# Attention: the negated row maximum in one accumulating product on the scores, and the epsilon of the key norm as a column of the squares

**Profile.** One profiled execution on the slowest core, in us unless ns is written; L12 is line 12 of the kernel. 1 busy time (PEld: TensorE's weight loads), 2 busy tenths in 40 slices (PEclk: granted clock), 3 DMA queues, 4 the chain that ended last, 5 costly groups with the idle time before them and its releaser, 6 DMA issues.

```text
span 459.0 us, 6252 instructions; the slowest of 8 cores (450.2 to 459.0 us)
## 1 busy us (share of the span) xinstructions
PE 381.2 (83%) x2236; PEld 314.6 (69%) x2236; DVE 336.1 (73%) x502; ACT 255.8 (56%) x398; POOL 274.7 (60%) x171
## 2 busy tenths in 40 slices
PE   5687677776756988989898988989898889499997
PEld 1224555554543968778697977979887679399995
DVE  2689999999987354578678778687787576954353
ACT  3437477777771344555667567686757547143510
POOL 1455399998923178884556756877772346345440
PEclk9776789999986999999999999999999989788887
DMA  8929500000002355420264222212310003333301
GB/s 193 305 95 271 166 0 0 2 0 1 0 1 91 114 182 165 147 79 27 63 236 159 96 69 68 89 52 71 114 71 0 2 17 122 137 139 137 139 1 46
DMA packets 9104, 42.09 MB, mean 92 GB/s; under 512 B 976, under 2 KB 1104, under 8 KB 7408
## 3 DMA queue, kind: packets, MB, share of 16 engines
q1 hardware_dynamic: 9072, 41.68, 28.0%
HBM read 41.12 MB, written 0.56 MB: 91 GB/s over the span
## 4 chain that ended last, share of the span: by engine, by line
DVE 37%; PE 33%; issue 11%; ACT 8%; POOL 7%; DMA 3%; SPq 1%; DVEq 0%; ACTq 0%; POOLq 0%
PE bank L368 12%; DVE state L1037 11%; PE bank L1666 8%; POOL f_w L510 4%; ACT f_w L639 3%; DMA f_raw<-ffn_w 3%; POOL f_raw L504 3%; DVE c_kms L1109 2%; PE bank L1476 2%; DVE c_max L1181 2%; DVE c_pT L1123 2%; DVE c_kss L1105 2%; PE bank L1525 2%; DVE c_nmax L1186 2%; PE bank L1582 2%
## 5 line engine op out<-in xcount | busy, mean ns | idle before, releaser
L547 POOL TENSOR_TENSOR drive<-du,Brow 128x1024 f32<-128x1024 f32 x30 | 69.7, 2355 | 9.7 <-DVE drive L1030 7.7
L1037 DVE TENSOR_TENSOR_SCAN state<-bank,drive 128x512 f32<-128x512 f32 x64 | 73.1, 1194 | 0.0
L587 POOL TENSOR_TENSOR e_w<-e_raw,e_w 128x2048 fp32r<-128x2048 f32 (+1 forms) x9 | 40.9, 4539 | 34.7 <-ACT e_w L853 34.7
L1666 PEld LDWEIGHTS bank<-e_xT,e_w 128*128 128x128 f32 x384 | 50.9, 211 | 0.8 <-issue 0.3
L1666 PE MATMUL bank<-e_xT,e_w 128*128 128x256 f32 x384 | 51.5, 298 | 0.0
L701 ACT ACTIVATE bank<-delta,aneg 128x512 f32<-128x512 f32 x64 | 44.0, 689 | 12.6 <-DVE state L1037 11.0
L396 POOL TENSOR_TENSOR c_w<-c_raw,c_w 128x1024 fp32r<-128x1024 f32 (+1 forms) x24 | 48.8, 2034 | 0.0
L582 POOL TENSOR_SCALAR c_p<-c_p,c_rsum 128x512 f32<-128x512 f32 x32 | 22.8, 728 | 31.6 <-DVE c_rsum L1193 31.6
L1445 PE MATMUL bank<-ident,state 128*128 128x128 f32 x128 | 18.5, 289 | 27.0 <-DVE state L1037 27.0
L1476 PE MATMUL bank<-f_xT,f_w 128*128 128x256 f32 x264 | 35.4, 292 | 6.2 <-POOL f_w L510 6.2
L1476 PEld LDWEIGHTS bank<-f_xT,f_w 128*128 128x128 f32 x264 | 33.2, 195 | 10.2 <-POOL f_w L510 9.1
(11 more groups left out here) (188 smaller groups left out, 909.6 us busy)
## 6 DMA issues: line engine op xcount, KB each, us to landing
e_raw<-expert_w SPq DMA_DIRECT2D x8, 1536.0 KB, 8.4
f_raw<-ffn_w SPq DMA_DIRECT2D x11, 768.0 KB, 4.6
c_raw<-attn_w SPq DMA_DIRECT2D x16, 512.0 KB, 3.7
Brow<-B_rows SPq DMA_DIRECT2D x4, 1024.0 KB, 11.9
c_raw<-attn_w SPq DMA_DIRECT2D x8, 256.0 KB, 3.5
v_w_first<-value_w SPq DMA_DIRECT2D x1, 1536.0 KB, 17.3
state<-x_gate SPq DMA_DIRECT2D x1, 1024.0 KB, 10.6
ctxT<-ctxT SPq DMA_DIRECT2D x2, 256.0 KB, 4.0
```

Of the source, the lines that this page charges most:

```text
L547: nc.gpsimd.tensor_tensor(drive[:, n % 2, two], du[:, two, :], bc(Brow[:, n, :].unsqueeze(1), [P, 2, S]), ALU.mult).then_inc(a_drive_pool, 1)
L587: nc.gpsimd.tensor_tensor(e_w[e % E_SPLIT][:, 1, first:last], e_raw[:, e % E_RAW, first:last], e_w[e % E_SPLIT][:, 0, first:last].bitcast( ...
L1037: nc.vector.tensor_tensor_scan(state[:, n % 2, t], bank[at % DECAY_BANKS][:, :], drive[:, n % 2, t], 0.0, ALU.mult, ALU.add).then_inc(a_sc ...
L1666: last = nc.tensor.matmul(bank[4 + 2 * (e % 2) + which][:, i * T:(i + 1) * T], e_w[e % E_SPLIT][:, w, which, k * EI + i * P:k * EI + (i + ...
```

**Timings so far.**

| | us |
|---|---|
| median of 3 runs | 461.34 (459.31 to 462.61) |
| the profiled execution, its own time | 460.74 |
| span of its slowest core, 6 | 459.0 |
| spans of the eight cores | 450.2 to 459.0 |
| granted TensorE clock of the cores | 0.962 (core 0) to 0.923 (core 6) |

**Reference program.**

```python
def rmsnorm(x, g, eps=1e-5):
    var = jnp.mean(jnp.square(x), axis=-1, keepdims=True)
    return x * jax.lax.rsqrt(var + eps) * g
q = (hidden_states @ Wq).reshape(B, Sq, H, D)          # D = 128, H = 16
k = (encoder_hidden_states @ Wk).reshape(B, Skv, H, D)
v = (encoder_hidden_states @ Wv).reshape(B, Skv, H, D)
q = rmsnorm(q, gq)
k = rmsnorm(k, gk)
scores = jnp.einsum('bqhd,bkhd->bhqk', q, k) / np.sqrt(D)
attn = jax.nn.softmax(scores, axis=-1)
out = jnp.einsum('bhqk,bkhd->bqhd', attn, v).reshape(B, Sq, H * D) @ Wo
```

**Patch.** The key squares get a 129th column for each of the four groups, which holds the epsilon and is set once; ScalarE squares with the scale 128 to the power -1/2, so that one sum gives mean plus epsilon, and c_kms goes. GpSimd makes a negated copy c_nrq of the queries' factor. VectorE multiplies the scores by it in one operation that writes its 512 columns to c_p (which the exponential then writes over) and accumulates their minimum into c_nmax; the row maximum and the small product go. With that, the waits for c_p and for c_nrq stand ahead of the maxima.

```diff
     (GpSimd)
             def key_norm(p, m):
-                pool.wait_ge(c_kms_s, 2 * p + m + 1)
-                nc.gpsimd.tensor_tensor(c_rk[:, m * ST:(m + 1) * ST], c_kms[:, m * ST:(m + 1) * ST], minus_half[:, 0:ST],
+                pool.wait_ge(c_kss_s, 2 * p + m + 1)
+                nc.gpsimd.tensor_tensor(c_rk[:, m * ST:(m + 1) * ST], c_kss[:, m * ST:(m + 1) * ST], minus_half[:, 0:ST],
                                         ALU.pow).then_inc(c_rk_s, 1)
...
+                if t == KEYS_AT:
+
+                    pool.wait_ge(c_ctx_lo, 1)
+                    for m in range(2):
+                        nc.gpsimd.memset(c_ksq[m][:, :, HD:HD + 1], EPS).then_inc(c_eps, 1)
...
                 nc.gpsimd.tensor_tensor(c_rq[:, p % 2, :], c_qms[:, :], minus_half[:, 0:2 * TT], ALU.pow
                                         ).then_inc(c_rq_s, 1)
+                pool.wait_ge(c_rq_s, p + 1)
+                nc.gpsimd.tensor_scalar(c_nrq[:, p % 2, :], c_rq[:, p % 2, :], -1.0, 1.0, ALU.mult, ALU.mult
+                                        ).then_inc(c_nrq_s, 1)
     (ScalarE)
-                nc.scalar.activation(c_ksq[m], ring_bank(("K", p, m))[:, :], ACT.Square).then_inc(c_ksq_s, 1)
+                nc.scalar.activation(c_ksq[m][:, :, 0:HD], ring_bank(("K", p, m))[:, :].rearrange("p (j d) -> p j d", d=HD),
+                                     ACT.Square, scale=HD ** -0.5).then_inc(c_ksq_s, 1)
     (VectorE)
             def keys_sums(p, m):
                 mine = slice(m * ST, (m + 1) * ST)
                 dve.wait_ge(c_ksq_s, 2 * p + m + 1)
-                nc.vector.reduce_sum(c_kss[:, mine], c_ksq[m].rearrange("p (j d) -> p j d", d=HD), AX_X
-                                     ).then_inc(c_kss_s, 1)
-                dve.wait_ge(c_kss_s, 2 * p + m + 1)
+                if p == 0:
+                    dve.wait_ge(c_eps, 2)
                 need(dve, c_rk_s, 2 * (p - 1) + m + 1)
-                nc.vector.tensor_scalar(c_kms[:, mine], c_kss[:, mine], 1.0 / HD, EPS, ALU.mult, ALU.add
-                                        ).then_inc(c_kms_s, 1)
+                nc.vector.reduce_sum(c_kss[:, mine], c_ksq[m], AX_X).then_inc(c_kss_s, 1)
...
             def maxima(h):
                 p, m = divmod(h, 2)
+                need(dve, c_exp, (h - 1) * TT)
+                if h >= 2:
+                    dve.wait_ge(c_ring, c_done(("T", h - 2, 1)))
+                dve.wait_ge(c_nrq_s, p + 1)
                 for j in range(TT):
                     dve.wait_ge(c_score, h * TT + j + 1)
-                    nc.vector.reduce_max(c_max[:, h % 2, j:j + 1], score_bank(h, j)[:, :], AX_X).then_inc(c_max_s, 1)
-                dve.wait_ge(c_rq_s, p + 1)
-                need(dve, c_exp, (h - 1) * TT)
-                for j in range(TT):
-                    dve.wait_ge(c_max_s, h * TT + j + 1)
-                    nc.vector.scalar_tensor_tensor(c_nmax[:, h % 2, j:j + 1], c_max[:, h % 2, j:j + 1], -1.0,
-                                                   c_rq[:, p % 2, m * TT + j:m * TT + j + 1], ALU.mult, ALU.mult
-                                                   ).then_inc(c_nmax_s, 1)
+
+                    nc.vector.tensor_scalar(c_p[:, h % 2, j, :], score_bank(h, j)[:, :],
+                                            c_nrq[:, p % 2, m * TT + j:m * TT + j + 1], None, ALU.mult, ALU.min,
+                                            accum_out=c_nmax[:, h % 2, j:j + 1]).then_inc(c_nmax_s, 1)
```

More of the change, by code:

```diff
@@ L171, in build @@
     xn = keep("xn", [P, TT, D])
-    ctxT = keep("ctxT", [P, CK, S])
+    ctx_all = keep("ctx_all", [P, CK * S + ST])
+    ctxT = ctx_all[:, 0:CK * S].rearrange("p (k s) -> p k s", k=CK)
     ctx_parts_at = (keep.at + 31) // 32 * 32
@@ L243, in build @@
     c_qsq = ctxT[:, 0, :].rearrange("p (m s) -> p m s", m=2)
-    c_ksq = [ctxT[:, 1, :], sb("c_ksq", [P, 2 * HW])[:, :]]
+    c_ksq = [t.rearrange("p (j d) -> p j d", d=HD + 1)
+             for t in (ctx_all[:, S:S + ST * (HD + 1)], sb("c_ksq", [P, ST * (HD + 1)])[:, :])]
     c_kss = sb("c_kss", [P, ST * 2])
-    c_kms = sb("c_kms", [P, ST * 2])
     c_rk = sb("c_rk", [P, ST * 2])
@@ L249, in build @@
     c_rq = sb("c_rq", [P, 2, 2 * TT])
-    c_max = sb("c_max", [P, 2, TT])
+    c_nrq = sb("c_nrq", [P, 2, 2 * TT])
     c_nmax = sb("c_nmax", [P, 2, TT])
@@ L303, in build @@
     c_vhi_s, c_vlo_s = sem("c_vhi"), sem("c_vlo")
-    (c_const, c_ctx_hi, c_ctx_lo, c_ring, c_free, c_ksq_s, c_kss_s, c_kms_s, c_rk_s, c_hi, c_qsq_s,
-     c_rq_s, c_score, c_max_s, c_nmax_s, c_exp, c_rsum_s, c_prob, c_wo, c_x) = (
+    (c_const, c_ctx_hi, c_ctx_lo, c_ring, c_free, c_eps, c_ksq_s, c_kss_s, c_rk_s, c_hi, c_qsq_s,
+     c_rq_s, c_nrq_s, c_score, c_nmax_s, c_exp, c_rsum_s, c_prob, c_wo, c_x) = (
         sem("c_" + s) for s in
-        ("const", "ctx_hi", "ctx_lo", "ring", "free", "ksq", "kss", "kms", "rk", "hi", "qsq", "rq",
-         "score", "max", "nmax", "exp", "rsum", "prob", "wo", "x"))
+        ("const", "ctx_hi", "ctx_lo", "ring", "free", "eps", "ksq", "kss", "rk", "hi", "qsq", "rq", "nrq",
+         "score", "nmax", "exp", "rsum", "prob", "wo", "x"))
     c_whi, c_wlo = ({w: sem(f"c_w{w}_{h}") for w in WEIGHTS} for h in ("hi", "lo"))
```

**Predicted.** TensorE's waits for VectorE's c_kn were taken to bound the saving: 10.9 us in six pairs plus about 1.5 in the last, about a third given back, leaving 8: 461.3 - 8 = 453.3 us, range 447.5 to 459.5.

**Outcome.** Faster: a run takes 2.8% less time than it did.

The changed kernel takes 447.62 us (median of 4 runs, 447.31 to 448.32), against 460.77 for the kernel before (also 4 runs): a ratio of 0.9715, 95% interval 0.9676 to 0.9754, so about 13 us less. The profiled execution took 447.31 us, the span of its slowest core, 3, is 445.5. Beside the experiments the kernel before was run again: 461.25 us, the median of 7 runs.

The account below looks back on a forecast made before the run.

Parts of the forecast that it names:

- What bounds the kernel: Attention, per pair of heads: TensorE busy 17.20 of 19.0 us, waiting for VectorE's c_kn, 10.9 us in six waits.
- What the change takes away: VectorE in attention: c_kms (1.49 us) and c_nmax (2.23 us for two), both stalling beside GpSimd, leave its order of work.
- What VectorE saves: VectorE, per pair of heads: loses 1.49, 2.23 and 0.27 us, gains 4 x 0.1, about 3.6 us less.
- The duration of the new product: VectorE's product reading scores from PSUM: 0.75 us, taken from the c_k product, where the row maximum takes 0.67.
- The sum, 10.9 us in the pairs: Attention's six pairs: c_kn comes over 1.8 us sooner, so the saving is TensorE's whole wait, 10.9 us.
- About a third of that to be given back: Off the saving: TensorE meets next waits (c_pT, GpSimd's probabilities), the stage behind may lose clock; 8 us remain.
- About 1.5 in the last pair: Last pair of heads: about 1.5 us saved, as two maxima and two c_nmax stand ahead of the last exponentials.
- The first exponential one product earlier: Softmax in each pair: the first exponential also starts one product earlier; no separate size given.

**Why the prediction was right, and where its sizes were off.**

The prediction was 453.3 us, 8 us less than before, with a range of 447.5 to 459.5. The kernel takes 447.62 us, 13 us less. It lies inside the range by 0.1 us, which is luck: the direction and the mechanism held, the size was too small. The main cause is that two small VectorE operations no longer stand until a product of GpSimd is done; with only this standing taken away, and no operation taken out, the kernel takes 448.41 us.

- **What bounds the kernel: right.** The prediction read that TensorE is busy for all but 1.8 us of a pair of heads and waits there for VectorE's normalised keys (c_kn), 10.9 us in six waits. In the changed kernel these waits are gone, and a pair takes 17.6 to 17.8 us instead of 19.7 (one of the six 18.7, with a wait of 0.8 us for c_k in it); in the one from 281.60 to 299.30 us TensorE is busy throughout.
- **What the change takes away: right, and it is the main cause.** The prediction said that two small VectorE operations, the epsilon of the key norm (128x4) and the negated maximum (128x1), stand until GpSimd's 2.4 us product is done. Shown: a kernel that keeps both operations in their places, but as accumulating products with one SBUF input, has them take 0.16 us, and 0.21 for each of two, where they stood up to 1.63 us, and 2.23 for the two, and takes 448.41 us, as good as the whole change with its 447.62. So about 12 of the 13 us are those stalls, not the number of operations. The ports behind the stall no run shows; the times agree with the Trainium skill, "SBUF — State Buffer", section "Who interferes with whom": VectorE and GpSimd share a pair of ports under an exclusive lock, which a tensor_scalar from SBUF to SBUF can take, except the form that writes out its accumulator, and an operation with two SBUF inputs contends too while GpSimd's reads SBUF. The 1.49 us and 0.16 us of the same 128x4 operation, without and with the accumulator, fit it.
- **What VectorE saves: nearly right.** The prediction reckoned 3.6 us less in a pair. On the slowest cores VectorE is busy 15.8 us of a pair of 19.7 us before (284.0 to 303.7) and 12.5 us of 17.7 after, 3.3 less.
- **The duration of the new product: right.** 0.75 us was taken from a similar product, which ran beside this one of GpSimd in the kernel before; the new one measures 0.742 to 0.752 us, and never stalls.

```profile
307.79 1.29 POOL L396 TENSOR_TENSOR c_w<-c_raw,c_w 128x512 fp32r<-128x512 f32 x1
```

- **The sum, 10.9 us in the pairs: right.** Attention became 12.1 to 12.5 us shorter on each of three cores. Nearly all of that lies between the first and the last turn of keys; on core 6 it is 12.3 us, 1.0 in the stretch ahead of the six pairs (204.34 to 230.28 us before, 204.18 to 229.12 after), which the sum had not counted, and 11.3 in the pairs behind it.
- **"About a third of that to be given back": this step failed.** It took 4 us off for next waits and for more loss of clock. The next waits came to little: TensorE waits 0.8 us for the key products (c_k) and 1.2 us for the probabilities, where the latter had cost 0.7 before; the wait for the turned probabilities (c_pT), which the prediction named, fell from 2.0 to 0.8 us. On the slowest cores the clock did not fall: in the stage behind, the granted clock is 0.84 in both kernels, and that stage takes 89.3 us (core 3) against 88.0 (core 6; core 3 took 88.9). On core 0, which had 0.96 there before and was not the slowest, it is 0.84, and the stage takes 88.6 us instead of 82.7. That core had a lower clock than before from the start (0.77 against 0.90 in the first 100 us), ahead of anything that the change touches, so this is not shown to come from the change. The size of the discount rested on no row.
- **"About 1.5 in the last pair": failed too, the other way.** From the last turn of keys to the first expert product both kernels take 21.8 to 22.0 us. There the negated factor c_nrq is new ahead of the maxima: they wait until GpSimd's power of 1.01 us and the new 0.20 us product behind it are done, where the old row maxima ran meanwhile. The first exponential of this pair so starts 1.0 us later, counted from the last small VectorE operation ahead of it, and the third at the same time as before (4.44 us against 4.37), so that nothing is won.
- **The first exponential one product earlier: worth nothing.** In the pair looked at ScalarE waits for TensorE at this point, and starts 1.3 us after the first maximum is there; and the kernel that keeps both maxima ahead of the first exponential takes as good as the same time, 448.41 us.

The parts of the change, measured by themselves: the key norm's part alone takes 454.17 us against 461.25, the softmax part alone 449.90. In the attention they save 6.1 and 11.3 us, and both together only 12.3, since after that TensorE has no wait left to give. With the softmax part alone, the epsilon's operation still stands about 1.8 us in each pair, and attention takes only about 1 us more than with both.

**What to carry to other kernels.**

Look in the timeline for small VectorE operations that last longer than their size explains and end when a GpSimd operation ends; giving them an accumulator and a single SBUF input may be worth as much as removing them (here 12.8 us against 13). What the removal is worth is the wait of the bounding engine behind it, no more: two parts that each fill the same wait must not be added. And a discount for what might be given back needs a row of its own, as the gain does.

**What the runs showed of the hardware.**

- An operation of four columns per partition can take 1.5 to 1.9 us, where it takes 0.26 us at another place in the pair: it stands until GpSimd's product is done. Its size gives no protection, and in the busy time the stall counts as work: the kernel with both small operations in the accumulating form has 48 VectorE instructions more than the kernel before, and VectorE is busy 316.8 us instead of 336.1.
- It works the other way round as well. In the changed kernel, GpSimd's power of four columns takes 1.02 us, and 1.98 us when VectorE's c_vlo, with two SBUF inputs, has started just before it; it then ends 0.9 us after c_vlo does, about its usual length:

```profile
286.18 1.02 POOL L560 TENSOR_TENSOR c_rk<-c_kss,minus_half 128x4 f32<-128x4 f32 x1
...
289.47 1.27 DVE L1142 TENSOR_TENSOR c_vlo<-c_vraw,c_vhi 128x1024 fp32r<-128x1024 f32 x1
...
289.63 1.98 POOL L560 TENSOR_TENSOR c_rk<-c_kss,minus_half 128x4 f32<-128x4 f32 x1
```

- The accumulating form costs VectorE 0.08 us for the read of the accumulator, which the trace shows beside the next operation rather than ahead of it.
